# Four graph layers on one core: edge tables over 128 partitions, folded messages and ScalarE one-hots in the first layer

## Chip, cores, metric

One core of one Trainium2 chip. The metric is device time in microseconds, the median of several runs. Engines are named TensorE (PE, with weight loads as PEld), VectorE (DVE), ScalarE (ACT), GpSimd (POOL) and SyncE (SP).

## What is computed

A graph of 6250 nodes (64 features each) and 200,000 edges passes four layers, each followed by a residual and a layer norm. The change touches what prepares the edges and the first layer:

```
radial = silu(edge_attr @ w1 + b1) @ w2 + b2          # per edge 4 paths w00,w01,w10,w11 of 16x16
out0 = a*(einsum('eu,e,euw->ew', x0, sh0, w00) + einsum('eui,ei,euw->ew', x1, sh1, w11)/sqrt3)
out1 = a*(einsum('eu,ei,euw->ewi', x0, sh1, w01) + einsum('eui,e,euw->ewi', x1, sh0, w10))/sqrt3
agg  = segment_sum([out0, out1], dst) / max(deg, 1)
```

Layer 2 is a relational layer (64 edge types, 8 bases), layer 3 a normalised graph convolution, layer 4 two hops of hyperbolic message passing. They read the records that the first stages write.

## The kernel before

Everything runs on one core in phases, each a block in which every engine has its own instruction stream; semaphores tie them together. Counting semaphores (`ch.step` adds one, `ch.sync` waits for all so far, `ch.do` is both) order the operations on one engine.

**Rank stage** (`rank_phase`). Edges lie as 125 partitions x 1600 columns. For each of 49 node chunks VectorE compares, scans and copies (L230 to L232), and so gives every edge a slot in an order sorted by its destination chunk (groups of 256 slots; `SLOTS` rows in DRAM). SyncE meanwhile fills the record tables.

**Scatter stage** (`scatter_phase`). 100 blocks of 16 columns (16 x 125 edges), two buffers (`q`). SyncE loads attributes and types. VectorE makes `kinds` (L471: one-hot of the edge type), does one step of the ranking by source beside it (`beside`: in the first 50 blocks `count_node`, in the last 50 `order_node`), waits until the scatter of the block two before has left its buffer (L473 waits on `sent`), writes three fields of the record (L474 to L476), and only then tells TensorE (`typed`, L478). TensorE multiplies (L365), ScalarE applies silu (L404 to L408), VectorE makes one-hots for the degrees (L481, L483) and splits the result in bf16 parts (L489 to L492); GpSimd then sends the 16 columns to DRAM with one indirect DMA each (L345), 125 rows of 448 bytes.

**Stage and product stages**. `stage_phase` packs 16-byte records of the other order and stores them (L252). `product_phase` is the first layer: 104 blocks of 16 tiles (128 slots each). In each block:
- SyncE loads the records of the block (`load`, L719, once VectorE is done with the block two before: `rec_used`). In the first 100 blocks its queue alternates: `load` of block b, then a wait for `rcb_sent` (the other-order scatter of block b), then the load of the next 16-byte records.
- GpSimd copies indices, gathers 16 tiles of node features (L743), forms features (L752 to L759), and in the first 100 blocks scatters 16 columns of 125 16-byte records (L765).
- TensorE turns the hidden activations (L799, L801; ScalarE copies them out, L785), and per tile runs four 512-column matmuls (L809) into one of three PSUM buffers. At a block's end it first runs tiles 0 to 2 of the next block (`first_tiles`), then waits for `msg_done` and sums messages over nodes: 16 fp32 matmuls with the one-hot as weights and 64 message columns (L834, two records each in the trace, so 32).
- VectorE, per tile: two products (L873, L875) and a reduction (L882) into `red` (six groups of 16: two that make out0, one for w01, three for w10). At a block's end: reads the chunk numbers (`chunks`, register loads), adds the two out0 groups (L914), expands w01 by sh (L915), adds the w10 groups (L918), signals `msg_done`, makes the one-hot of the next block's lanes (`hots`, L866), then starts the next block's tiles. After product pair 2 it waits for `sum_done` and adds a group of sums to `acc` after each of the next eight tiles (L927).

The later stages (relation, spread, two hops) are not touched beyond table views.

## Time and profile before

| | |
|---|---|
| three runs | 24249.39, 24275.14 (median), 24309.42 us |
| profiled execution | 24266.6 us |
| its span | 24264.7 us, mean granted clock 0.635 |
| rank stage | to about 520 us |
| scatter stage | 556 (first scatter) to 3195 us |
| product stage | 3297 (first product tile) to 9820 us |
| relation, spread, hops | from 9820 us |

A stretch is read by comparing each engine's busy time with the stretch's length, then by asking what ended the idle time of the engine that is nearly full. Idle time of the others costs nothing. Start times of successive instructions on one engine tell its pace, which the busy time alone does not (0.30 us pass between two indirect DMAs). The granted clock of TensorE is 1.00 at 2.4 GHz and 0.50 at 1.2 GHz; a value between is a mix over the stretch.

### The profile page before, as it was taken

Reading aid. Unit: us, or ns where it says so; the run is one execution under the profiler, and the core shown is the slowest. Engines: PE = TensorE matmul, PEld = TensorE weight load, DVE = VectorE, ACT = ScalarE, POOL = GpSimd, SP = SyncE. Lnnn points to the kernel's source line nnn. Section 1 sums busy time; section 2 is a strip of 40 time slices with the busy share of each in tenths; the row PEclk is TensorE's granted clock in tenths of the full one; section 3 lists DMA queues with packets and bytes.
Section 4 is the critical chain, followed back from the end, with each engine's and each line's share of the span. In section 5 each row is a group of like instructions: output and inputs, shape, how many; then the busy total and the mean of one; then the engine's idle time right before and its main releaser. Section 6 shows DMA issues by size and latency. Waiting matters only on the chain. (4 is left out here: it accounts for less than half of the span.)

```text
span 24264.7 us, 210564 instructions
## 1 busy us (share of the span) xinstructions
PE 10179.1 (42%) x47565; PEld 6740.3 (28%) x47566; DVE 15200.1 (63%) x25611; ACT 3264.2 (13%) x8142; POOL 13008.2 (54%) x12678
## 2 busy tenths in 40 slices
PE   0332245555555555566663333223333332333323
PEld 0332222222222222222223333222223231223222
DVE  7555579999999999666661111245555554555556
ACT  0111000000000000000000000022322232322223
POOL 0888866666666666455542666344344424344442
PEclk9999975555555555788885555555555555555555
DMA  4332211111111111111120111411111122111112
GB/s 177 70 68 62 60 38 25 25 23 25 25 24 23 25 25 25 21 22 22 22 17 12 23 23 23 38 45 46 46 47 48 43 36 53 46 48 48 43 46 41
DMA packets 1151522, 957.56 MB, mean 39 GB/s; under 512 B 803963, under 2 KB 920315, under 8 KB 1150739
## 3 DMA queue, kind: packets, MB, share of 16 engines
q0 software_dynamic: 419904, 437.84, 10.3%
q1 hardware_dynamic: 730960, 512.22, 8.1%
q8 instruction: 257, 4.21, 0.1%
q14 instruction: 401, 3.28, 0.0%
HBM read 734.68 MB, written 210.63 MB: 39 GB/s over the span
## 5 line engine op out<-in xcount | busy, mean ns | idle before, releaser
L1541 POOL DMA_INDIRECT tail<-ball,h_idx x3328 | 3346.4, 1006 | 5165.3 <-DVEq L1911 3571.5
L809 PE MATMUL p_rad<-w_stack,hid_t 99*128 99x512 bf16 (+1 forms) x6656 | 2890.4, 591 | 2453.8 <-DVEq L900 1091.0
L1572 PE MATMUL h_sum<-head,h_hot 128*128 128x64 f32 x6656 | 1466.2, 380 | 4883.7 <-ACT head L1627 2839.0
L882 DVE TENSOR_REDUCE red<-prod 128x96 f32<-128x1536 f32 x1664 | 2896.7, 1741 | 3.5
L1572 PEld LDWEIGHTS h_sum<-head,h_hot 128*128 128x128 f32 x6656 | 1438.9, 306 | 4938.5 <-issue 4936.6
L345 POOL DMA_INDIRECT rec_a<-rec,slot x1600 | 2152.0, 1345 | 520.0 <-issue 513.0
L765 POOL DMA_INDIRECT rec_b<-l_rcb x1600 | 2082.3, 1301 | 570.6 <-issue 514.3
L1185 POOL DMA_INDIRECT l_xg<-h_tab,l_idx x1664 | 1569.9, 943 | 1324.2 <-ACT l_idx L1170 496.0
L1007 POOL DMA_INDIRECT l_xg<-x_tab,l_idx x1664 | 1570.1, 944 | 1302.6 <-DVE l_idx L1072 684.2
L1021 PE MATMUL l_sum<-outer,l_hot 128*128 128x512 f32 x3328 | 1849.0, 712 | 999.0 <-issue 379.8
L809 PEld LDWEIGHTS p_rad<-w_stack,hid_t 99*128 99x128 bf16 (+1 forms) x6656 | 781.2, 131 | 4211.1 <-issue 4162.9
L743 POOL DMA_INDIRECT l_xg<-in_x,l_idx x1664 | 1577.8, 948 | 524.6 <-issue 475.5
L873 DVE TENSOR_TENSOR prod<-p_rad,feat 128x768 f32<-128x768 f32 x1664 | 1576.8, 948 | 87.2 <-PE p_rad L809 45.7
L875 DVE TENSOR_TENSOR prod<-p_rad,feat 128x768 f32<-128x768 f32 x1664 | 1572.8, 945 | 0.0
L1197 PE MATMUL l_sum<-l_xg,l_hot 128*128 128x64 f32 x3328 | 769.7, 396 | 1668.1 <-issue 1310.8
L365 PE MATMUL p_all<-w_all,kinds 97*125 97x40 f32 x3200 | 691.1, 409 | 1790.7 <-DVEq L478 1790.7
L664 DVE TENSOR_TENSOR acc_nodes<-acc_nodes,l_sum 128x64 f32 x832 | 183.6, 221 | 1898.9 <-remote 1476.5
L1685 DVE TENSOR_TENSOR h_hot<-h_row,h_ends 128x1024 f32<-128x1024 f32 x260 | 318.3, 1224 | 1606.3 <-remote 1339.3
L1021 PEld LDWEIGHTS l_sum<-outer,l_hot 128*128 128x128 f32 x3328 | 720.3, 227 | 2127.0 <-issue 2126.3
L1557 PE MATMUL h_head<-ball_parts,hot_t 128*128 x9984 | 1012.8, 256 | 623.4 <-issue 612.0
L785 ACT ACTIVATE hid_t<-l_turn 96x1024 bf16<-96x1024 bf16 x416 | 423.9, 1019 | 6187.8 <-PE l_turn L801 2364.3
L1056 DVE TENSOR_TENSOR outer<-l_pcoef,l_xg 128x1024 f32<-128x1024 f32 x832 | 1016.1, 1221 | 379.9 <-issue 283.8
(399 smaller groups left out, 19000.2 us busy)
## 6 DMA issues: line engine op xcount, KB each, us to landing
hot_t<-rows_l SPq DMA_DIRECT2D x208, 512.0 KB
rec_a<-fill SPq DMA_DIRECT2D x128, 728.0 KB, 19.5
l_rec<-rec_a SPq DMA_DIRECT2D x104, 896.0 KB, 4.9
rhot_t<-rows_r SPq DMA_DIRECT2D x208, 384.0 KB
tail<-ball,h_idx POOLq DMA_INDIRECT x3328
t<-in_type SPq DMA_DIRECT2D x100, 500.0 KB
l_xg<-in_x,l_idx POOLq DMA_INDIRECT x1664
l_xg<-x_tab,l_idx POOLq DMA_INDIRECT x1664
```

The costliest lines, as they stand in the source:

```text
L345: pool.indirect_dma_start(rec_a[:, :], bass.IndirectOffsetOnAxis(ap=slot[q][:, j:j + 1], axis=0), rec[q][:, j, :], None).then_inc(sent[q], 16)
L743: pool.indirect_dma_start(xg[q][:, j, :], None, x[:, :], bass.IndirectOffsetOnAxis(ap=idx[q][:, j:j + 1], axis=0)).then_inc(gathered[q], 16)
L765: pool.indirect_dma_start(rec_b[:, :], bass.IndirectOffsetOnAxis(ap=rcb[q][:, j, 3:4].bitcast(U32), axis=0), rcb[q][:, j, :], None).then_i ...
L809: ins = pe.matmul(p_rad[j % 3][:, h * 512:(h + 1) * 512], hid_t[j // 4 % 2][0:K3 + 3 * (1 - i), j % 4, i, :], w_stack[i][0:K3 + 3 * (1 - i ...
L873: ch.step(dve.tensor_tensor(o[:, 0:48, :].rearrange("p (a w) u -> p a w u", a=3), w[:, 0:3], bc(f[:, j, 0:3, :].unsqueeze(2), [P, 3, MUL, ...
L875: ch.step(dve.tensor_tensor(o[:, 48:96, :].rearrange("p (w i) u -> p w i u", i=3), bc(w[:, 3].unsqueeze(2), [P, MUL, 3, MUL]), bc(f[:, j, ...
L882: ch.step(dve.tensor_reduce(red[:, j, :], prod[j % 3][:, :, :], AX, ALU.add))
L1007: pool.indirect_dma_start(xg[u][:, j, :], None, table[:, :], bass.IndirectOffsetOnAxis(ap=idx[u][:, j:j + 1], axis=0)).then_inc(gathered[u ...
L1021: ins = pe.matmul(p_sum[k % 4][:, :], hot[q][:, 2 * k + j, :], outer[k % 3][:, j, :, :].rearrange("p b d -> p (b d)"), start=(j == 0), sto ...
L1185: pool.indirect_dma_start(xg[u][:, j, :], None, table[:, :], bass.IndirectOffsetOnAxis(ap=idx[u][:, j:j + 1], axis=0)).then_inc(gathered[u ...
L1541: pool.indirect_dma_start(tg[q][:, j, :], None, table[:, :], bass.IndirectOffsetOnAxis(ap=idx[q][:, j:j + 1], axis=0)).then_inc(gathered[q ...
L1572: ins = pe.matmul(p_sum[u % 2][:, j % BT // 2, :], hot[j // HP8 % 3][:, j % HP8, :], hg[:, j, 0:D], start=(j % 2 == 0), stop=(j % 2 == 1))
```

## The change

1. Edge tables lie over 128 partitions, 1600 columns each; the 4800 surplus edges carry node number 6400, which no chunk matches, and their own slots behind the tables (`DUMP`), made by an iota where a memset stood. All instructions that had 125 partitions have 128; the counts of blocks and DMAs stay.
2. In the scatter stage `typed` is signalled right after `kinds`, ahead of `beside`.
3. The w2 paths are reordered, so that out0's second group lies beside the w10 groups in `red`: one 64-column matmul reads `red` itself, and a second one with the same weights adds the 48 columns of the w01 message. The addition L918 goes. `red` is doubled.
4. `hots` leaves VectorE: ScalarE makes the one-hot by 16 `Abs(lane - column)` and one `Relu(1 - ...)`, after its second copy of the block. Record loads also wait for `hot_done`, TensorE's sums too.
5. The chunk numbers are read beside the last two tiles.
6. SyncE loads records one pair of blocks ahead of the waits for `rcb_sent`.

No line of the hop phase is in the diff.

```diff
-EP = 125
-ET = E // EP
+EP = P
+ET = 1600
+EPAD = EP * ET - E
+PAD_NODE = (NC + 1) * P
...
+DUMP = dict(base=SLOTS + 1 - E, channel_multiplier=ET, allow_small_or_imprecise_dtypes=True)
...
+            pool.iota(acc[:, :], [[1, ET]], **DUMP).then_inc(iota_done, 1)
...
-            dve.wait_ge(iota_done, 3)
+            dve.wait_ge(iota_done, 4)
...
-                ch.step(dve.memset(acc[:, :], 0.0))
...
+            pool.iota(order[:, :], [[1, ET]], **DUMP).then_inc(dumped, 1)
...
-                ch.step(dve.memset(order[:, :], 0.0))
+                dve.wait_ge(dumped, 1)
...
-                    ch.step(dve.tensor_scalar(kinds[q][0:NREL1, :], ...))
+                    ch.do(dve.tensor_scalar(kinds[q][0:NREL1, :], ...))
+                    dve.sem_inc(typed, 1)
                     beside(it * 2 + (q - first))
                     dve.wait_ge(sent[q], it * (16 * C) + 16)
...
                     ch.step(dve.tensor_copy(slot[q][:, :], g["slot"][0][:, cols]))
-                    ch.sync()
-                    dve.sem_inc(typed, 1)
...
-        red = sb("red", [P, BT, 96])
-        msg = sb("msg", [P, BT, D])
+        red = [sb(f"red{q}", [P, BT, 96]) for q in range(2)]
+        msg = sb("msg", [P, BT, 3 * MUL])
...
             def load(it, q):
                 b = it * 2 + q
                 sp.wait_ge(rec_used, b + 1)
+                sp.wait_ge(hot_done, b + 1)
...
+            for q in range(2):
+                load(0, q)
             with sp.Fori(0, SB // 2 - 1) as it:
                 for q in range(2):
-                    load(it, q)
+                    load(it + 1, q)
                     sp.wait_ge(rcb_sent[q], it * (16 * BT) + 16 * BT)
...
+            def hots(b, q, it):
+                hold(act, turn, rec_in[q], it * 16 + 16)
+                hold(act, turn, sum_done, b + 1)
+                for j in range(BT):
+                    ins = act.activation(hot[q][:, j, :], g["row"][:, :], ACT.Abs, scale=-1.0, bias=rec[q][:, j, R_LANE:R_LANE + 1])
+                ins.then_inc(away, 1)
+                hold(act, turn, away, b + 1)
+                act.activation(hot[q][:, :, :], hot[q][:, :, :], ACT.Relu, scale=-1.0, bias=g["ones"][:, 0:1]).then_inc(hot_done, 1)
...
+                    for k in range(BT // 4):
+                        hold(act, turn, turned, b * (BT // 4) + k + 1)
+                        hold(act, turn, rad_done, b * BT + 4 * k + 1)
+                        act.activation(hid_t[k % 2][0:K3, :, :, :], p_turn[:, :, :, :], ACT.Copy).then_inc(kept, 1)
+                        if k == 1:
+                            hots(b, q, it)
...
                 hold(pe, turn, msg_done, b + 1)
+                hold(pe, turn, hot_done, b + 1 + SEED)
                 hold(pe, turn, added, b + 1)
                 for j in range(BT):
-                    ins = pe.matmul(p_sum[:, j // 2, :], hot[q][:, j, :], msg[:, j, :], start=(j % 2 == 0), stop=(j % 2 == 1))
+                    pe.matmul(p_sum[:, j // 2, :], hot[q][:, j, :], red[q][:, j, 2 * MUL:6 * MUL], start=(j % 2 == 0), stop=False)
+                    ins = pe.matmul(p_sum[:, j // 2, MUL:D], hot[q][:, j, :], msg[:, j, :], start=False, stop=(j % 2 == 1))
...
+                    if j >= BT - BG // PACK:
+                        chunk.extend(chunks(dve, g["map"][0], b * (BG // PACK) + (j - (BT - BG // PACK))))
-                reduce(BT - 1, 0)
-                chunk = [c for w in range(BG // PACK) for c in chunks(dve, g["map"][0], b * (BG // PACK) + w)]
+                reduce(BT - 1, q, 0)
                 ch.sync()
...
-                ch.step(dve.tensor_tensor(msg[:, :, 0:MUL], red[:, :, 0:MUL], red[:, :, MUL:2 * MUL], ALU.add))
-                ch.do(dve.tensor_tensor(m1, bc(red[:, :, 32:48].unsqueeze(3), ...), ...))
+                ch.step(dve.tensor_tensor(m1, bc(red[q][:, :, MUL:2 * MUL].unsqueeze(3), ...), ...))
+                ch.do(dve.tensor_tensor(red[q][:, :, 2 * MUL:3 * MUL], red[q][:, :, 2 * MUL:3 * MUL], red[q][:, :, 0:MUL], ALU.add))
                 dve.sem_inc(rec_used, 1)
-                ch.do(dve.tensor_tensor(msg[:, :, MUL:D], msg[:, :, MUL:D], red[:, :, 48:96], ALU.add))
                 dve.sem_inc(msg_done, 1)
-                if left:
-                    hots(1 - q, it + q)
```

Not shown: the same reordering in GpSimd's feature lines and in the scaling of w2 (two instructions become four), views cut to `SLOTS` rows, nine semaphores of the scatter stage that are now shared with later stages and cleared after it, and the padding on the host.

## Rows read from the trace of the kernel before

**Rows 1.** Windows: scatter stage in halves, product stage. Busy us (xcount) by engine, clock, DMA.
```profile
556.10:1837.50 1281.40, 433.60 (x3340) 424.86 (x3340) 656.08 (x746) 146.28 (x234) 1029.34 (x828) 1.00 0.33 69
1866.00:3195.50 1329.50, 379.27 (x2944) 374.44 (x2944) 771.53 (x692) 129.40 (x207) 1099.02 (x757) 1.00 0.29 60
3297.00:9820.00 6523.00, 3856.75 (x13282) 1834.12 (x13280) 6297.19 (x6236) 421.89 (x414) 4340.03 (x4380) 0.55 0.13 24
```
**Rows 2.** Lines L345 and L743 by source: duration in ns, min/median/max.
```profile
L345 POOL DMA_INDIRECT rec_a<-rec,slot x1600: 1172/1180/4018, 556.2 to 3194.2; - x178
...
L743 POOL DMA_INDIRECT l_xg<-in_x,l_idx x1664: 940/944/1000, 3266.4 to 9709.6; - x185
```
**Rows 3.** Timeline of GpSimd in a scatter block: start us, length us.
```profile
2016.55 1.18 POOL L345 DMA_INDIRECT rec_a<-rec,slot  x1 [0.30 <-issue]
2018.03 1.18 POOL L345 DMA_INDIRECT rec_a<-rec,slot  x1 [0.30 <-issue]
```
**Rows 4.** Waits of VectorE in the scatter stage: total us, times, longest.
```profile
DVE rec L474 <- DMA rec_a<-rec,slot: 652.0, 96, 7.5
```
**Rows 5.** DMA queue of GpSimd, packets and MB: window of 16 scatters, window of 32 gathers.
```profile
q0 software_dynamic: 1024, 0.91, 14.2%
...
q0 software_dynamic: 1024, 1.05, 10.0%
```
**Rows 6.** Timeline of VectorE around the end of a product block.
```profile
5049.69 3.53 DVE L882 TENSOR_REDUCE red<-prod 128x96 f32<-128x1536 f32 x2
5054.31 0.89 DVE L914 TENSOR_TENSOR msg<-red 128x256 f32<-128x256 f32 x1 [1.08 <-issue]
...
5056.21 0.96 DVE L918 TENSOR_TENSOR msg<-msg,red 128x768 f32<-128x768 f32 x1
5057.41 2.29 DVE L866 TENSOR_TENSOR l_hot<-row,l_rec 128x2048 f32<-128x2048 f32 x1 [0.24 <-DVE msg L918]
5059.62 0.95 DVE L873 TENSOR_TENSOR prod<-p_rad,feat 128x768 f32<-128x768 f32 x1
...
5068.26 0.95 DVE L873 TENSOR_TENSOR prod<-p_rad,feat 128x768 f32<-128x768 f32 x1
```
**Rows 7.** Groups of GpSimd, product stage: busy us, mean ns | idle us before.
```profile
L765 POOL DMA_INDIRECT rec_b<-l_rcb x1599 | 2081.0, 1301 | 569.4 <-issue 513.1 <-POOL feat L759 56.3
...
L738 POOL CAST l_idx<-l_rec 128x16 uint32<-128x16 f32 x103 | 20.9, 203 | 786.8 <-DMA l_rec<-rec_a 786.8
```
**Rows 8.** Timeline of TensorE: tiles and sums of that block, sums of a later one.
```profile
5052.49 3.50 PE L809 MATMUL p_rad<-w_stack,hid_t 99*128 99x512 bf16 x8
5057.52 5.58 PE L834 MATMUL l_sum<-msg,l_hot 128*128 128x64 f32 x32 [1.53 <-DVEq L919]
...
5244.32 3.76 PE L834 MATMUL l_sum<-msg,l_hot 128*128 128x64 f32 x32 [0.47 <-DVEq L919]
```
**Rows 9.** Windows of two bursts of sums (L834): busy of PE, of PEld, clock.
```profile
4619.00:4626.00 7.00, 6.86 (x32) 6.89 (x32) 0.50 0.04 1
5244.20:5248.00 3.80, 3.68 (x32) 3.65 (x32) 1.00 0.04 1
```
**Rows 10.** Windows of TensorE, 1.4 us ahead of seven successive bursts (three shown).
```profile
5866.70:5868.10 1.40, 0.00 (x0) 1.00 0.00 0
...
6178.30:6179.70 1.40, 0.23 (x1) 0.50 0.00 0
6240.70:6242.10 1.40, 0.00 (x0) 1.00 0.00 0
```
**Rows 11.** Groups of ScalarE in the later stages.
```profile
L1604 ACT ACTIVATE h_hot<-row,h_lanes 128x128 f32<-128x128 f32 x1200 | 364.3, 385 | 0.0
...
L1607 ACT ACTIVATE h_hot<-h_hot,h_one 128x1024 f32<-128x1024 f32 x150 | 172.2, 1148 | 18.8 <-ACT h_hot L1604 0.4
```
**Rows 12.** Timeline of VectorE in the rank stage and where the product stage begins.
```profile
27.71 1.39 DVE L191 MEMSET acc<- 125x1600 f32 x1 [0.28 <-issue]
...
3238.98 0.23 DVE L844 CAST l_ident_b<-ident 128x128 bf16<-128x128 f32 x1 [25.82 <-PEq L239]
```

More of the change, by code:

```diff
@@ L307, in scatter_phase @@
         sent = [sem(f"sent{q}") for q in range(2)]
-        ready = sem("s_ready")
-        chain_s = sem("s_chain")
-        typed = sem("typed")
-        hots = sem("hots")
-        edges_done = sem("edges_done")
-        deg_done = sem("deg_done")
-        acted = sem("acted")
-        split = sem("split")
-        turn = sem("s_turn")
+        again = shared(g, ["h_" + n for n in ("row_ready", "chain", "picked", "hot_done", "taken", "sum_done", "relu_done", "scaled", "turn")])
+        ready, chain_s, typed, hots, edges_done, deg_done, acted, split, turn = again
+        ctx.callback(clear_shared, nc, again)
         block = ctx.enter_context(nc.Block())
@@ L703, in product_phase @@
                                      "rec_used", "w_done", "turn", "chain", "pool_chain", "feat_done", "w_split", "w_stacked", "added"))
+        away, hot_done = sem("l0_away"), sem("l0_hot_done")
         block = ctx.enter_context(nc.Block())
-        ra = rec_a.rearrange("(n p k) r -> p n (k r)", p=P, k=2)
+        ra = rec_a[0:SLOTS, :].rearrange("(n p k) r -> p n (k r)", p=P, k=2)
         @block.sync
@@ L848, in _ @@
             dve.wait_ge(loaded, 32)
-            ch.step(dve.tensor_scalar(w2s[:, 0:MUL * MUL], w2s[:, 0:MUL * MUL], alpha, None, ALU.mult))
-            ch.step(dve.tensor_scalar(w2s[:, MUL * MUL:COLS], w2s[:, MUL * MUL:COLS], alpha * 3.0 ** -0.5, None, ALU.mult))
+            for a in range(4):
+                path = slice(a * MUL * MUL, (a + 1) * MUL * MUL)
+                ch.step(dve.tensor_scalar(w2s[:, path], w2s[:, path], alpha if a == 2 else alpha * 3.0 ** -0.5, None, ALU.mult))
             ch.sync()
@@ L858, in _ @@
             dve.sem_inc(w_done, 1)
-            lane3 = bc(g["row"][:, :].unsqueeze(1), [P, BT, P])
             dve.sem_inc(tile_done, 3)
             dve.sem_inc(rec_used, SEED)
-            def hots(q, trip):
-                dve.wait_ge(rec_in[q], trip * 16 + 16)
-                ch.step(dve.tensor_tensor(hot[q][:, :, :], lane3, bc(rec[q][:, :, R_LANE:R_LANE + 1], [P, BT, P]), ALU.is_equal))
             def products(b, q, j):
@@ L937, in body @@
                 ch.restart()
-            hots(0, 0)
             first_tiles(0, 0)
```

68 lines of the change are left out of this document (36 added, 32 removed).

## Prediction

> **What bounds the kernel now.** I read the windows by stage first. In the scatter stage GpSimd looks 80% busy (1029.34 of 1281.40 us, 1099.02 of 1329.50) and VectorE about half [rows 1]; the timeline shows why GpSimd is nevertheless full: one indirect DMA starts 1.48 us after the other, 1.18 of it busy, 0.30 the gap that every pair has [rows 3]. VectorE waits 6.8 us a block (652.0/96) for GpSimd's DMAs to leave the buffer [rows 4]. So GpSimd's 1600 issues set this stage. In the product stage VectorE is busy 6297 of 6523 us, at a TensorE clock of 0.55 [rows 1]. 6523/104 gives 62.7 us a block. GpSimd's own cycle there is nearly as long: 16 scatters at 1.301+0.30 and more idle, 2081.0+569.4 us in all, or 25.7 a block, 16 gathers at 0.944+0.30 (19.9), 7.6 waiting for the record load (786.8/103), and features [rows 2, 7]. VectorE is the bound, with GpSimd close behind.
>
> **Scatter stage.** Both scatters take 125 rows. L345 has a median of 1180 ns, the 128-row gather L743 one of 944 [rows 2]. The queue shows what differs: 16 scatters put out 1024 packets, 64 each; 32 gathers put out 1024, 32 each [rows 5]. The length of an issue thus seems to follow the packets, which the count of 125 makes worse, and not the direction. Bounds for a 128-row scatter: 1180 ns (no gain) and 944. I take 944, the nearest row in shape. 1600 x 0.236 = 378 us off a chain that GpSimd sets. Cover for the rest: GpSimd's block falls from about 24.8 (1281.40/51.75 blocks of 16) to 21.0 in the first half and from 28.1 to 24.3 in the second; VectorE's own work is 12.7 and 16.3 a block, so it still waits. The early `typed` takes about 7 us of TensorE's matmuls out of VectorE's later wait for ScalarE, but VectorE afterwards waits for the buffer anyway: 0. If GpSimd were no longer the bound it would be worth up to 4 us a block. The added wait in `ch.do` holds up `beside` by 0.1 us, under the same cover. Products of the later scatter L765 gain the same 3.8 us a block, on GpSimd alone.
>
> **Small parts.** Two memsets of 1.39 us plus 0.28 idle leave the rank stage, one the scatter stage [rows 12]: -5. Each iota (no row of that size; between a memset's 1.4 and 4 us) runs on GpSimd before anyone waits for it: 0. The store of the 16-byte records keeps VectorE idle for 25.82 us ahead of the product stage [rows 12]. Bounds: no gain and nearly all of it; I take -12, the middle. Two more scaling instructions and the cleared semaphores: +1. Extra pad rows: 2.4% more bytes, 0. Sum -16, so that with the scatter -394 stand ahead of the product stage. What the Trainium skill says here (DMA: Bandwidth & Descriptors, the section on why a semaphore is incremented by 16): the number of engines is the largest divisor up to 16, so 5 for 125 partitions and 16 for 128. By it alone the store would shrink to 5/16, 8 us, and the small parts would be -22.
>
> **Product stage, VectorE.** From the start of L918 to the first product of the next block 3.41 us pass (5056.21 to 5059.62): the addition and the one-hot, with their waits. All of it goes. The 1.08 us of idle time ahead of L914 is register loads; they move beside two reductions of 1.77 us, which hide them. L914 and L915 keep their shapes and only swap. So -4.5 us a block [rows 6], 104 x 4.5 = -468 us, if nothing else comes last.
>
> **Product stage, the queues passed.** ScalarE gets 16 x 0.385 + 2 x 1.148 = 8.5 us a block [rows 11], after its second copy, and is busy 4 us of 62 now [rows 1]; the copy queued behind is due at tile 8, some 14 us later: 0. SyncE's record load waits for `rec_used` ahead of the small load; that one is due a block later: 0. GpSimd loses its 7.6 us of waiting for records and 3.8 in scatters, so its cycle falls to about 51: it stays out of the way of a 58 us block.
>
> **Product stage, TensorE: the cost.** A block's sums go from 32 records to 64, for the same weights are loaded again for 48 columns. Count from the end of the last products (5049.69 = 0). TensorE finishes tile 2 of the next block at 6.3 (5052.49+3.50). Today `msg_done` comes at 7.5, the sums start at 7.83 after 1.53 us of idle [rows 8], and product 3 of the next block, which needs them and tile 3, starts at 18.6. In the changed kernel VectorE finishes messages at 5.4 (9.93-4.5) and wants tile 3 at 5.4+8.64 = 14.1 [rows 6]. The sums start at 6.3. A burst of 32 takes 6.86 us with the clock at 0.50 and 3.68 at 1.00 [rows 9]. For the 48-column half I take 7/8 (loading 128 and twice 48 against 128 and twice 64); bounds are a half and the whole. Then 64 records last 12.9 us low, 6.9 high. Tile 3 adds 1.8 us low (3.50/2), so it ends at 21.0 or, high, 14.1 to 15.0. Stall of VectorE: 7.0 us low, about 0.4 high.
>
> **Which clock.** Today most bursts run low. But just ahead of them, while TensorE idles, the clock stands at 1.00, or partly so, in six of seven blocks (1.00 in the first and the last, 0.50 in the one exception) [rows 10]; tiles 0 to 2 have raised it, and it is lost in the idle 1.5 us. Where that gap was only 0.47 us, the whole burst ran at 1.00 [rows 8, 9]. The change takes the gap away, so I expect the high level in six of seven blocks: stall 6/7 x 0.4 + 1/7 x 7.0 = 1.35 us. Net -(4.5-1.35) x 104 = -328 us.
>
> **Sum.** 24266.6 - 394 - 328 = 23545; I predict 23540 us. This is against the profiled execution's own time, which lies 9 us below the median of the three, 0.04%, so the median is not treated apart. A measurement of this kernel can tell about 0.3%, 73 us, from no change.
>
> **Rivals.**
> - A, the forecast: 50%. Own range 23440 to 23680.
> - B, no stall at all: the sums always run high, and GpSimd's features no longer fall on the message operations (L914 lasted 0.89 us in the block shown). 24266.6-394-468 = 23405, and some 50 us less if each block also wins 0.5: 23355. Against it: one gap of seven at 0.50. The Trainium skill has a rule for this (TensorE: Matmul & The Clock Gate, Part 1): sustained activity releases the throttle. By that rule all long bursts would be fast and B holds; the burst at 4619 us, 6.86 us without a gap and low throughout, speaks against it. 19%.
> - C, the sums run low in every block: stall 7.0, net +2.5 x 104 = +260, so 24133. For it: most bursts today. 9%.
> - D, a scatter costs 1180 ns whatever its rows (no 128-row scatter is in the trace): 23540+378 = 23918. 14%.
> - E, slower: TensorE's sums become the wait of every block. They start no earlier than today (7.83), the 48-column half costs as much as the other, all low: 7.83+13.7+1.8 = 23.3, a stall of 9.2 us. Product +489, total 24362. It decides once the stall passes 4.5+394/104 = 8.3 us. Against it: messages are ready 2 us earlier. 4%.
> - F, it doesn't do what it says: the record load still comes late and scatters stay at 1.18, so GpSimd's cycle holds the block at about 62 us and only the small parts remain: 24250. 4%.
>
> **How the numbers follow.** The time is A's. The range 23300 to 23940 holds A, B and D; left out are C, E and F with 17%, and a little at the edges. Faster by over 0.3%: A to D less their tails, 0.91. Within 0.3%: F and a part of C, 0.05. Slower: E, 0.04.
>
> **What the profile of the changed kernel would show.** L345's successor at a median near 944 ns and 32 packets each, the scatter stage about 378 us shorter; if the median stays at 1180, D. First products of successive blocks 59.5 us apart; 58.2 would be B, 65 C. `hots` on ScalarE, no idle ahead of the message operations, no wait of GpSimd's index copy for the record load. In TensorE's bursts of 64, a length near 7 us in most blocks with the clock at 1.00; lengths near 13 us followed by a wait of VectorE for p_rad would prove the clock argument wrong, and a wait at the first addition to `acc` comes from the same place. Later stages should keep their lengths to within some us.

## The result and the profile after

The changed kernel takes 24408.47 us (median of 8 runs, 24370.39 to 24449.47) against 24274.1 us (8 runs, 24249.39 to 24309.42): a ratio of 1.0055, with a 95% interval of 1.0044 to 1.0066. It is slower by 0.55%, where 3% faster was forecast. The profiled execution took 24446.01 us, its span is 24444.2.

From the start of each stage's first instruction to that of its last, in us, before and after:

```
stage                    before   after   difference   forecast
rank                      518.8   506.7    -12          -3
scatter                  2672.5  2649.1    -23        -378
order records, store       39.1    19.0    -20         -12
product                  6581.7  6841.3   +260        -328
two hop stages           8451.1  8414.5    -37           0
```

The hop stages were not touched; the sixteen later versions, which leave them alone too, have 8306 to 8457 us there, so this is how executions differ. The forecast's two large terms are what failed. First the windows of the three stages, as in [rows 1].

```profile
542.00:1836.00 1294.00, 437.91 (x3112) 432.77 (x3113) 576.90 (x682) 136.55 (x219) 778.26 (x776) 1.00 0.27 65
1864.00:3160.00 1296.00, 430.10 (x3210) 415.67 (x3210) 834.97 (x765) 140.66 (x225) 1018.03 (x803) 1.00 0.27 66
3240.00:10024.00 6784.00, 3747.26 (x16610) 1907.91 (x16608) 5942.44 (x6028) 1109.24 (x2165) 3770.13 (x4380) 0.60 0.10 23
```

In the first half GpSimd fell from 1029 us of 1281 to 778 of 1294: it has become idle, and the half has not become shorter. The second half did become shorter. VectorE lost 355 us of work in the product stage (6297 to 5942) and the stage is longer. So neither engine that I held for the bound is the bound any more.

**The scatter, by source** (duration min/median/max, as in [rows 2]) was forecast at 944 ns and is 969, its pace 1.27 us where [rows 3] has 1.48, with 32 packets each. The waits of VectorE in the first half (total us, times, longest) say who took the gain: the wait for the scatters was 357.9 us, 49 times, in the same half before ([rows 4] has the whole stage) and is 140.6 now, and one put down to "remote", 403.5 us, is new.

```profile
L343 POOL DMA_INDIRECT rec_a<-rec,slot x1600: 965/969/4037, 542.0 to 3158.7; - x178
```

```profile
DVE ohl L478 <- remote: 403.5, 20, 22.8
DVE rec L473 <- DMA rec_a<-rec,slot: 140.6, 24, 6.5
```

The timeline of VectorE shows such a wait: `kinds` made and `typed` signalled at 984.3, then 22.5 us before the one-hots L478, which wait for `deg_done`.

```profile
983.00 1.28 DVE L469 TENSOR_SCALAR kinds<-t,lane 64x2048 f32<-64x2048 int32 x1 [0.71 <-issue]
984.53 1.88 DVE L426 TENSOR_SCALAR_CACHE_REDUCE s_mask<-high,row 128x1600 f32<-128x1600 f32 x1 [0.26 <-DVE kinds L469]
...
992.19 0.18 DVE L473 TENSOR_SCALAR rec<-node 128x16 f32 x1 [5.77 <-DMA rec_a<-rec,slot]
...
992.46 0.16 DVE L475 COPY slot<-slots 128x16 uint32 x1
1015.14 2.29 DVE L478 TENSOR_TENSOR ohl<-s_row,low 128x2048 bf16<-128x2048 f32 x1 [22.52 <-remote]
```

The timeline of TensorE in the same 36 us explains it. The degree matmuls L369 have their records at 979, the matmuls of the next block start at 984.97 and run as before for 10 records, and then come one by one, their starts 0.70 us or a multiple of it apart. In the kernel before, all 32 took 6.5 us from the first start to the last in every block.

```profile
979.10 1.49 PE L369 MATMUL p_deg<-ohh,ohl 128*128 128x49 bf16 x32 [1.40 <-issue]
984.97 2.33 PE L363 MATMUL p_all<-w_all,kinds 97*128 97x40 f32 x10 [4.38 <-issue]
987.63 0.23 PE L363 MATMUL p_all<-w_all,kinds 97*128 97x40 f32 x1 [0.33 <-issue]
988.35 0.22 PE L363 MATMUL p_all<-w_all,kinds 97*128 97x40 f32 x1 [0.49 <-issue]
989.07 0.23 PE L363 MATMUL p_all<-w_all,kinds 97*128 97x40 f32 x1 [0.50 <-issue]
...
994.71 0.23 PE L363 MATMUL p_all<-w_all,kinds 97*128 97x40 f32 x1 [1.91 <-issue]
997.55 0.22 PE L363 MATMUL p_all<-w_all,kinds 97*128 97x40 f32 x1 [2.62 <-issue]
...
1015.11 0.45 PE L363 MATMUL p_all<-w_all,kinds 97*128 97x40 f32 x2 [1.18 <-issue]
```

The trace also records when a semaphore was updated. `deg_done` for those degree matmuls came at 1015.12, 34.5 us after their last record; `edges_done` came at 1015.58. The record of a matmul is thus no proof that its signal is out. Blocks go in pairs, TensorE's matmuls starting 14.3 us after the last block's and then some 39: 26.8 us a block instead of 24.6.

**The second half has the same pace and no such steps.** There `beside` is a comparison, a scan and a copy (L430 to L432) in place of one comparison that counts. The timelines of GpSimd, VectorE and TensorE in one block:

```profile
2046.70 3.31 POOL L343 DMA_INDIRECT rec_a<-rec,slot  x1 [0.30 <-issue]
```

```profile
2045.68 3.55 DVE L431 TENSOR_TENSOR_SCAN s_run<-ones_et,s_offs,s_mask 128x1600 f32<-128x1600 f32 x1
```

```profile
2044.85 7.02 PE L363 MATMUL p_all<-w_all,kinds 97*128 97x40 f32 x32 [2.82 <-DVEq L470]
```

While VectorE does this work and makes `kinds`, four scatters in a row take 1.5 to 3.3 us each, and TensorE's 32 records run through in 7.0 us. I read from it that the slower scatters spare TensorE there; no run takes the scan away to test it.

**The product stage.** Mean time from one tile's products to the next (blocks 20 to 94), tile 0 to 1, 1 to 2 and so on, and from the last tile to the next block:

```
        0-1   1-2   2-3   3-4   4-5   5-6   6-7   7-8   8-9 ...  end    block
before  1.73  3.39  3.52  3.52  3.52  3.52  3.52  3.52  3.52    11.71   62.5
after   1.74  3.39  4.69  3.77  5.13  5.97  4.95  3.55  3.52     7.01   64.9
```

The work at the end is down by 4.70 us, as forecast (4.5). Step 2-3, the wait for the sums and tile 3, is up by 1.17 (forecast 1.35). Then 5.8 us are lost in steps 3 to 8, where nothing was forecast. Groups of the product stage (busy, mean ns | idle before, what ended it), as in [rows 7]:

```profile
L888 DVE TENSOR_TENSOR prod<-p_rad,feat 128x768 f32<-128x768 f32 x1662 | 1580.2, 951 | 725.6 <-remote 504.7 <-PE p_rad L827 109.5 <-issue 52.6
...
L744 POOL DMA_INDIRECT l_xg<-in_x,l_idx x1648 | 1562.4, 948 | 517.9 <-issue 471.0 <-POOL lane_a L741 46.9
L766 POOL DMA_INDIRECT rec_b<-l_rcb x1599 | 1550.6, 970 | 557.5 <-issue 457.3 <-POOL feat L760 100.2
...
L739 POOL CAST l_idx<-l_rec 128x16 uint32<-128x16 f32 x103 | 20.9, 203 | 1631.9 <-DMA l_rec<-rec_a 1631.9
```

The 504.7 us of "remote" ahead of L888 are most of the loss. L739's idle time, 786.8 before and 1631.9 now, says that GpSimd has time to spare. The timeline of VectorE in a block:

```profile
6001.28 0.96 DVE L931 TENSOR_TENSOR msg<-red,l_rec 128x768 f32<-128x768 f32 x1
6002.16 0.42 DVE L933 TENSOR_TENSOR red<-red 128x256 f32<-128x256 f32 x1
6002.93 0.96 DVE L888 TENSOR_TENSOR prod<-p_rad,feat 128x768 f32<-128x768 f32 x1 [0.35 <-DVE red L933]
...
6012.45 0.96 DVE L888 TENSOR_TENSOR prod<-p_rad,feat 128x768 f32<-128x768 f32 x1 [0.80 <-PE p_rad L827]
...
6020.40 0.96 DVE L888 TENSOR_TENSOR prod<-p_rad,feat 128x768 f32<-128x768 f32 x1 [0.82 <-PE p_rad L827]
...
6023.80 0.21 DVE L941 TENSOR_TENSOR acc_nodes<-acc_nodes,l_sum 128x64 f32 x1
6027.46 0.96 DVE L888 TENSOR_TENSOR prod<-p_rad,feat 128x768 f32<-128x768 f32 x1 [3.46 <-remote]
```

TensorE over the same time, with tiles 3 and 4 in the first record, then 5, 6 and 7:

```profile
6011.07 1.90 PE L827 MATMUL p_rad<-w_stack,hid_t 99*128 99x512 bf16 x8
...
6013.25 1.03 PE L827 MATMUL p_rad<-w_stack,hid_t 99*128 99x512 bf16 x4
6014.47 1.02 PE L827 MATMUL p_rad<-w_stack,hid_t 99*128 99x512 bf16 x4 [0.20 <-issue]
6017.99 1.86 PE L827 MATMUL p_rad<-w_stack,hid_t 99*128 99x512 bf16 x4 [2.49 <-issue]
```

VectorE's products at 6027.46 are those of tile 6, whose records end at 6015.5. They start 0.02 us behind an update of `rad_done` at 6027.44. In blocks 20 to 94 of the kernel before none of 1067 recorded updates of `rad_done` came more than 0.5 us behind the end of a tile's record; here 309 of 997 do, by up to 7.4 us. The records themselves keep their pace in this stage: 5 starts of TensorE's in these 75 blocks lie 0.70 or 1.40 us behind the one before. Only the signals are late. The gathers run from 5.9 to 24.7 us into each block, under turns, tiles 0 to 8 and sums; in the kernel before they ran from 30.3 to 49.1.

**What went as forecast.** VectorE's wait ahead of the product stage is 9.58 us against 25.82 [rows 12]:

```profile
3183.76 0.23 DVE L864 CAST l_ident_b<-ident 128x128 bf16<-128x128 f32 x1 [9.58 <-PEq L242]
```

The Trainium skill's rule (DMA: Bandwidth & Descriptors, why a semaphore is incremented by 16) gave 5/16 of it, 8.1 us; the trace has 1.5 us more, so it agrees in the main. The sums run as the clock argument had it. Window of one burst:

```profile
6003.90:6011.10 7.20, 6.39 (x32) 4.80 (x31) 0.99 0.48 136
```

64 records in 7.1 us at a clock of 0.99. Of the 104 bursts 92 lasted about 7.0 us from first to last start, 10 about 13.3; I had said six of seven, 6.9 and 12.9.

### The profile page after: what moved, and what is told of

Read it like the earlier page. It is cut to its first block and busy times, and to the rows that moved or that the text cites. A ratio compares the mean times of both kernels' runs of the same rounds, so it can differ in the third digit from the quotient of the medians.

```text
span 24444.2 us, 219467 instructions
## 1 busy us (share of the span) xinstructions
PE 10177.7 (42%) x50893; PEld 6874.9 (28%) x50894; DVE 14802.8 (61%) x25402; ACT 3958.2 (16%) x9910; POOL 12123.0 (50%) x12680
## 5 line engine op out<-in xcount | busy, mean ns | idle before, releaser
L827 PE MATMUL p_rad<-w_stack,hid_t 99*128 99x512 bf16 (+1 forms) x6656 | 2674.8, 553 | 3033.0 <-DVEq L924 1066.2
L343 POOL DMA_INDIRECT rec_a<-rec,slot x1600 | 1817.6, 1136 | 829.2 <-issue 823.8
L888 DVE TENSOR_TENSOR prod<-p_rad,feat 128x768 f32<-128x768 f32 x1664 | 1582.1, 951 | 768.1 <-remote 504.7
L827 PEld LDWEIGHTS p_rad<-w_stack,hid_t 99*128 99x128 bf16 (+1 forms) x6656 | 719.2, 122 | 4655.7 <-issue 4522.6
L766 POOL DMA_INDIRECT rec_b<-l_rcb x1600 | 1551.7, 970 | 558.6 <-issue 457.3
L1210 PEld LDWEIGHTS l_sum<-l_xg,l_hot 128*128 128x128 f32 x3328 | 760.0, 324 | 1678.6 <-issue 1677.6
```

The lines of the kernel that those rows point to most:

```text
L343: pool.indirect_dma_start(rec_a[:, :], bass.IndirectOffsetOnAxis(ap=slot[q][:, j:j + 1], axis=0), rec[q][:, j, :], None).then_inc(sent[q], 16)
L766: pool.indirect_dma_start(rec_b[:, :], bass.IndirectOffsetOnAxis(ap=rcb[q][:, j, 3:4].bitcast(U32), axis=0), rcb[q][:, j, :], None).then_i ...
L827: ins = pe.matmul(p_rad[j % 3][:, h * 512:(h + 1) * 512], hid_t[j // 4 % 2][0:K3 + 3 * (1 - i), j % 4, i, :], w_stack[i][0:K3 + 3 * (1 - i ...
L888: ch.step(dve.tensor_tensor(o[:, 0:48, :].rearrange("p (a w) u -> p a w u", a=3), w[:, 0:3], bc(f[:, j, 0:3, :].unsqueeze(2), [P, 3, MUL, ...
```

## The experiments

Each was run once, but for those with an interval. They ran on several chips, on which the kernel before took 24172 to 24371 us, so stages and blocks are compared, not single totals. A "lag" is what was seen above: TensorE's signals late, VectorE waiting.

**Undo one part each.** 125 partitions; kinds signalled late and one-hots on VectorE; loads late; one sum matmul a tile.

```
k1:  -EP = P          +EP = 125
k2:  -sem_inc(typed) behind kinds   +behind the copies;   -Abs, Relu on ScalarE   +is_equal on VectorE behind msg_done
k3:  -load(it + 1, q)               +load(it, q), no loads ahead of the loop
k4:  -matmul(... red[q][:, j, 32:96] ...); matmul(... msg ...)   +matmul(... red[q][:, j, 32:96] ...)
     +red[q][:, :, 48:96] += msg
```

> The changed kernel with edges over 125 partitions again (EP = 125, no pad edges), all else kept. Seen in the changed kernel: TensorE's completion signals come up to 35 us after its last matmul record in every second block of the first half of the scatter stage (pairs of blocks 14.4 and 38.6 us apart), and up to 13 us late in tiles 5 to 8 of each product block. Theory R (rows): this lag comes from the 128-row transfers over 16 DMA engines; then both blocks of a pair are 24 to 25 us long again in the scatter stage, its time 2672 us or less. Theory S (stream): the lag comes when TensorE is handed its next matmuls early, whatever the rows; then pairs stay uneven, the scatter stage takes 2640 us or more with L343's median back at 1180 ns. In the product stage R has the lag shrink only if the 16-byte records' scatter matters (it does not run then), so both have about 65.2 us a block.

> Two stages, two edits. Scatter stage: typed signalled late, after the copies, as in the kernel before, with 128 partitions kept. Theory S (the early signal makes TensorE's lag): no burst of L363 longer than 7 us, first half 21 to 22 us a block, second half about 25, stage about 2330 to 2400 us. Theory R (128 rows make it): pairs stay 14 and 38 us apart, about 2650 us. Product stage: the one-hots back on VectorE as one instruction, early record loads kept. VectorE then has 2.3 us more of its own. If ScalarE's part in the one-hots makes the lag, tiles 5 to 7 fall back to 3.5 us a step and the block is about 61 to 62 us; if it does not, the steps stay at 5 to 6 us and the block is 66 to 68.

> Record loads of the product stage in the old place, behind the wait for rcb_sent, all else as in the changed kernel; the scatter stage is untouched and should repeat (about 2649 us). Theory G (gathers): TensorE lags while GpSimd's gathers run in the first 25 us of a block, ahead of tiles 5 to 8; with the load late the gathers go back to 30 us and later, tile steps 4 to 8 fall to 3.5 us, block about 59.7 to 61 us. Theory T (the doubled sums with what follows them): the lag stays where it is, 65 us a block. If it moves with the gathers to tiles 8 to 13, G again.

> The changed kernel with one 64-column matmul a tile in the sums again and the third message addition (red plus msg, 128x768) back on VectorE. Theory T (the doubled sums make TensorE lag): the lag at tiles 5 to 8 goes, steps 3.5 us, block about 59.6 to 60.5 us (VectorE pays some 1.2 us for the addition). Theory G (gathers ahead of tiles 5 to 8): lag stays, block 65 to 66 us. Scatter stage untouched, about 2649 us.

Measured, with the kernels before and after beside them (scatter: us a block in each half; product: steps, block; gathers: us into the block):

```
        first  second | 2-3   3-4   4-5   5-6   6-7   7-8   end    block  gathers
before  24.6   28.2   | 3.52  3.52  3.52  3.52  3.52  3.52  11.71  62.5   30.3-49.1
after   26.8   25.3   | 4.69  3.77  5.13  5.97  4.95  3.55   7.01  64.9    5.9-24.7
k1      25.0   28.7   | 4.69  3.78  4.67  5.74  5.27  3.62   6.99  64.6    5.8-24.6
k2      26.8   25.3   | 4.53  3.86  4.06  4.92  4.19  3.59   9.41  64.4    3.8-22.6
k3      27.1   25.3   | 5.10  3.91  4.82  5.83  5.08  3.52   7.03  65.1    5.8-24.6
k4      27.3   25.3   | 3.72  3.52  3.58  4.70  5.06  3.58   8.57  62.6    4.9-23.7
```

k1 cleans the scatter stage, and takes back the gain of its second half. k2 shows that the early `typed` is not the cause. k3 didn't do what it was for: the record load waited for `rcb_sent` again, but the scatters now end 54 us into the block, so the gathers stayed where they were. In k4 the lag is smaller and later, not gone. Its block is 2.3 us shorter than the changed kernel's, so the second matmul cost more than the addition that it saved. No part undone removes the lag of the product stage; all of them have the gathers early. Theory T fell, theory G was not yet tested.

**Move the gathers.** GpSimd gets one more wait.

```
 ch.sync()
+hold(pool, turn, tile_done, b * BT + (3 + 8))
 for j in range(BT):
     pool.indirect_dma_start(xg[q][:, j, :], None, x[:, :],
...
-dve.sem_inc(tile_done, 3)
+dve.sem_inc(tile_done, 3 + BT)      (TensorE's values + BT as well; k5b: EP = 125 too)
```

> The changed kernel with one more wait on GpSimd: the gathers of a block start only once VectorE has been through 8 tiles of the block before (about 28 us into it; in the changed kernel they start at 5.9), everything else kept. The runs before showed that TensorE falls behind in the first 28 us of a block whatever was undone in the one-hots, the loads or the sums, always while the 16 gathers run; in the kernel before they ran 30 to 49 us into the block and nothing lagged. Theory G (a train of 128-row indirect DMAs that meets the dense part of TensorE's work, turns, tile 0 to 3 and the sums, makes the lag): tile steps 4 to 8 back at 3.5 us; but the 128-row scatters now end some 16 us into the next block and may bring a lag of their own: 59.7 us a block if scatters don't count, 61 to 66 if they do. Theory M (messages and doubled sums make it by themselves): steps stay at 4.7 to 6, block 65.

> The same gate on the gathers, and edges over 125 partitions again, so that the scatters that now reach into the dense part of TensorE's work have 125 rows. Theory G with rows (128-row trains disturb, 125-row ones don't): no lag anywhere in the product stage, block 59.5 to 60 us, product stage about 6240 us; scatter stage as in k1, 2685 us. If trains of 125 rows disturb as well, the block is as in k5a. Theory M: 65.

k5b: steps 3.52 from tile 3 on, block 60.0 us, product stage 6228 us from first to last product against 6763 in the changed kernel; 23881.58 us in one run beside 24172.07. Its groups:

```profile
L767 POOL DMA_INDIRECT rec_b<-l_rcb x1599 | 1906.2, 1192 | 570.2 <-issue 512.2 <-POOL feat L761 56.5 <-DMA l_rec<-rec_a 1.5
L889 DVE TENSOR_TENSOR prod<-p_rad,feat 128x768 f32<-128x768 f32 x1662 | 1580.9, 951 | 149.9 <-DVE acc_nodes L942 49.2 <-PE p_rad L828 44.5 <-DVE red L934 36.1
...
L745 POOL DMA_INDIRECT l_xg<-in_x,l_idx x1648 | 1562.6, 948 | 1245.3 <-DVEq L916 773.6 <-issue 470.8 <-POOL lane_a L741 0.9
```

L889 waits 149.9 us where L888 waited 725.6. In k5a, as far as this stage goes, only the rows of the small scatters differ, which now run on into the next block. All the lag is back, in one place: step 2-3 is 14.56 us, the block 69.0, more than either theory had. The first addition to `acc`, which waits for the sums, in the timeline of VectorE:

```profile
6038.57 1.74 DVE L898 TENSOR_REDUCE red<-prod 128x96 f32<-128x1536 f32 x1
6050.75 0.22 DVE L942 TENSOR_TENSOR acc_nodes<-acc_nodes,l_sum 128x64 f32 x1 [10.44 <-remote]
6050.88 0.95 DVE L889 TENSOR_TENSOR prod<-p_rad,feat 128x768 f32<-128x768 f32 x1
```

So a train of GpSimd's DMAs over the dense part of TensorE's work makes the lag, gathers or scatters, if they have 128 rows. Over its even part (a tile's 8 records in 3.5 us) the same gathers harm nothing. That held for the kernel before too: gathers late, and the scatters over its sums of 125 rows.

**Supply after a branch?** TensorE's loop of the scatter stage unrolled to ten blocks.

> The changed kernel with TensorE's loop of the scatter stage unrolled to ten blocks an iteration in place of two; the same instructions in the same order. In the changed kernel each slow burst of L363 stood in the first block after the loop's branch back (steps 39.3 us after it, 14.3 after the other). Theory I (supply of instructions after a branch): four of five slow blocks go, first half 21 to 23 us a block instead of 26.8, second half 25.1, stage about 2400 us. Theory O (the lag comes from the DMA train alone, wherever the branch is): slow blocks stay every second one, 26.8 us a block. If longer straight code starves all the more: over 27.

First half 27.5 us a block, pairs of 15.1 and 38 to 40: theory I fell. The DMA queues speak against a supply from memory as well: of the two that carry instructions, one (q8) moves nothing between 545 and 1810 us in the changed kernel, the other one packet.

```profile
q14 instruction: 1, 0.01, 0.0%
```

(The product stage of k6, untouched, came out at 63.4 us a block instead of 64.9; I have no explanation for that.)

**The first part alone.**

```
-typed, product stage as in the changed kernel
+as in the kernel before; 128 partitions, pad edges and DUMP kept
```

> The first part of the change alone: 128 partitions with pad edges; kinds signalled late, product stage as in the kernel before. Scatter stage: as in k2, 2620 us, with L343 at 969 ns. Product stage: the scatters of the 16-byte records have 128 rows and end some 20 us into the next block, over turns, first tiles and sums. Theory G with rows: a lag appears there in what was a smooth stage, block above 62.5 us by 1 to 6 us, total 24450 to 24800. Theory M (only new work of the product stage lags): block 62.5 us, total 24200 to 24260.

24078.68 us in one run beside 24172.07. Scatter stage 26.2 and 25.3 us a block; product 63.1, with the gathers at 2.7 to 21.5 and a lag of 1.0 us at step 6-7. That is less than theory G's 1 to 6 us a block, and the total is below what either theory had. Even the product stage as it was has moved its gathers forward, since the scatters got shorter. In the scatter stage it is now the degree matmuls that come one by one:

```profile
1040.25 7.02 PE L363 MATMUL p_all<-w_all,kinds 97*128 97x40 f32 x32 [12.49 <-issue]
...
1048.07 0.20 PE L369 MATMUL p_deg<-ohh,ohl 128*128 128x49 bf16 x1 [0.59 <-issue]
1048.77 0.26 PE L369 MATMUL p_deg<-ohh,ohl 128*128 128x49 bf16 x2 [0.50 <-issue]
...
1061.39 0.81 PE L369 MATMUL p_deg<-ohh,ohl 128*128 128x49 bf16 x15 [1.20 <-issue]
```

SyncE's queue does the same just then. Its own records (start, length, kind), raw, for one trip of its loop:

```
1040.151 0.016 ALU_OP            1041.622 0.014 DMA_DIRECT2D
1040.181 0.014 FUSED_REGOPS      1042.337 0.756 MOVE
1040.907 0.700 MOVE              1043.795 0.016 DMA_DIRECT2D
```

From 1040.181 to the second DMA are 3.6 us; the same instructions 21 us later take 0.5. TensorE's arithmetic is not what slows SyncE: both queues go on at one instruction in 0.70 us. VectorE, ScalarE and GpSimd have no more such gaps than in the kernel before.

**How many rows, and how much work of TensorE.** Rows of the record scatters (k8, k13) and TensorE's matmuls (k9) varied over ranges of blocks.

```
k8, k13:  -rec[q][:, j, :]   +rec[q][0:rows, j, :]   (slot the same)
k9:       -range(C), range(2)   +range(n_all), range(n_deg)
```

> The changed kernel with the rows of each record scatter varied over the first half of the scatter stage, 128 partitions of edges kept: blocks 0 to 7 scatter 128 rows; 8 to 17 128 rows with a small memset behind each, which slows the issues; 18 to 27 120 rows; 28 to 37 112 rows; 38 to 49 125 rows; second half 128. With 120 or 112 rows the records of the last 8 or 16 partitions are left out. Theory G with rows (only transfers spread over many DMA engines disturb TensorE): pairs of 14 and 38 us with 128, 120 and 112 rows, even 24.6 us with 125. Theory P (the pace of the issues disturbs, 1.27 us against 1.48): the paced blocks are even at 24 to 25 us with 128 rows too. Theory N (exactly 128 rows): only those blocks are uneven, 112 and 120 rows take 21 us.

> The changed kernel with TensorE's work varied over the first half of the scatter stage, scatters of 128 rows throughout: blocks 0 to 7 all of it; 8 to 17 no degree matmuls (left out); 18 to 27 4 of 16 matmuls of L363 (the others' records left out); 28 to 37 degree matmuls for one of the two kinds (the other left out); 38 to 49 all. Theory D (the dense burst of degree matmuls, 64 records in 1.3 us, is what falls behind during a train of 128-row scatters): without it the blocks are even at 21 us, with half of it in between, and with fewer L363 matmuls as uneven as now. Theory L (the L363 matmuls are what is slow): with 4 of 16 of them the long step falls from 38 to 22 us or less and leaving out the degrees changes little. If the lag is set by GpSimd's train alone, all segments stay at 14 and 38.

> The changed kernel with other row counts of the record scatters in the first half of the scatter stage: blocks 0 to 7 128, 8 to 17 127, 18 to 27 126, 28 to 37 96, 38 to 49 64 (with 96 and 64 the records of the other partitions are left out). Theory G with rows: the disturbance goes by how the count divides, so 96 and 64 (16 divides both) stay uneven, 126 (14) too, and 127 (a prime, 1) is even but slow to issue. Theory P (pace): the disturbance goes with the pace alone; 96 and 64 issue fastest, so they are the most uneven, 126 and 127 are uneven if their pace is under 1.4 us and even if not. A count whose pace is near 1.27 and whose blocks are even speaks for G against P.

> The changed kernel with a GpSimd memset of growing width behind each 128-row record scatter in the first half of the scatter stage: blocks 0 to 7 none, 8 to 17 128 columns, 18 to 27 384, 28 to 37 768, 38 to 49 1152. Theory G with rows (the split of the DMA over many engines disturbs TensorE and SyncE): TensorE's and SyncE's 0.70 us steps stay at a pace of 1.5 us and, fewer of them, beyond; a pair of blocks takes longer than twice 16 issues. Theory P (pace): at a pace of 1.49 us or slower the steps of blocks are even and the 0.70 us steps are gone, as with 125 rows.

All four by ranges, with GpSimd's pace (start to start in a train) and how many records of TensorE and SyncE start 0.70 or 1.40 us (within 0.03) after the one before, for ten blocks (other cuts of the same ranges give up to 3 more or fewer):

```
rows, pause        packets  issue us  pace us  us/block  TensorE  SyncE
125 (before)         64      1.180     1.48     24.6        0       0
125 (k8)             64      1.182     1.49     25.1        0       0
128 (after)          32      0.969     1.27     26.8       34      20
128 + 8 col. (k8)    32      0.975     1.28     26.5       17      24
120 (k8)             32      0.987     1.29     26.3       37      16
112 (k8)             32      0.933     1.24     27.7       11      19
126 (k13)            33      0.976     1.28     26.8       35      18
127 (k13)           223      2.54      2.85     72.5        0       0
96 (k13)             32      0.911     1.22     27.7       13      22
64 (k13)             32      0.897     1.20     27.6       23      21
128 + 128 col. (k12) 32      0.978     1.36     25.6       31      21
128 + 384 (k12)      32      0.978     1.58     26.7        0       3
128 + 768 (k12)      32      0.978     1.90     31.8        0       1
128 + 1152 (k12)     32      0.978     2.22     36.5        0       0
```

k8's memset was too small to slow anything (its expectation is open by it), and its other ranges could not part rows from pace: every count but 125 is both. k12 parts them: 128 rows at 1.58 us are as clean as 125 rows at 1.49, and each trip then takes its 16 issues and 1.3 us, 26.6 us in all, with even blocks. GpSimd there:

```profile
1299.41 0.75 POOL L350 MEMSET pause<- 128x768 f32 x1
1300.33 0.98 POOL L346 DMA_INDIRECT rec_a<-rec,slot  x1 [0.17 <-POOL pause L350]
```

So theory P holds and G with rows falls: 125 rows were harmless because they are slow to issue. Bytes and packets are not it either: 64 rows carry half the bytes and disturb, 127 rows put out seven times the packets of 128, in little more than twice the time, and don't. k9: without degree matmuls 25.1 us a block, with 4 of 16 of the others 26.3, with half the degrees 25.9, and with all 26.8 (blocks 0 to 7) and 27.8 (38 to 47), in pairs throughout (30 to 35 and 21.4 to 21.8); SyncE keeps its 20 or so steps in ten blocks whatever TensorE does. Less work of TensorE makes the lag smaller; none of its parts is the cause.

**Pace in the product stage.** First the gathers with 125 rows; then all 128 rows, and a memset of 384 columns behind each.

```
k14: -xg[q][:, j, :], idx[q][:, j:j + 1]   +xg[q][0:125, j, :], idx[q][0:125, j:j + 1]
k15: +hold(pool, turn, paused, b * BT + j + 1)
     +pool.memset(pause[:, :], 0.0).then_inc(paused, 1)
```

> The changed kernel with the gathers of the product stage taking 125 of their 128 rows (the node rows of the last 3 records of each tile are left out), in the same place 6 us into the block. Theory G with rows or P: TensorE's lag at tiles 3 to 8 goes, steps 3.5 us from tile 4 on, block 60 to 61 us, product stage 6230 to 6350 us against 6841. If the place of the gathers alone matters and not their rows, the block stays at 65. Scatter stage as in the changed kernel.

> The changed kernel with a GpSimd memset of 384 columns behind each gather of the product stage (in k12 that gave a pace of 1.58 us in place of 1.27); the gathers keep their 128 rows and their place some 6 us into the block. If the pace decides: tile steps 4 to 8 are 3.5 us, block 60.5 to 62 us as in k14, about 1% below the kernel before, though GpSimd does more work. If the rows decide: steps stay at 4.5 to 6, block 65 us, 0.5% slower than the kernel before.

k14 (pace 1.51): steps 3.52 from tile 3 on, block 61.5, product stage 6477 us, which is 127 above the upper end of what I expected. k15 (pace 1.55):

```profile
6009.77 1.00 POOL L746 DMA_INDIRECT l_xg<-in_x,l_idx  x1 [0.57 <-POOL lane_a L743]
6010.77 0.43 POOL L749 MEMSET l_pause<- 128x384 f32 x1
6011.37 0.98 POOL L746 DMA_INDIRECT l_xg<-in_x,l_idx  x1 [0.17 <-POOL l_pause L749]
```

Steps 3.52 again, block 61.5 us, 24153.56 us (4 runs) against 24356.37 (7 runs): 0.9922, 95% 0.9905 to 0.9938. The changed kernel was 1.0055. 16 memsets of 0.43 us a block, which compute nothing, make it 1.3% faster.

The lag is gone from steps 3 to 8 in both, but not all of its cost: step 0-1 is 2.3 us in k14 and 2.5 in k15 (1.7 in the changed kernel), step 2-3 5.8 and 5.7 (4.7 there), the end 7.7 and 7.6 (7.0 there). In k15 only 53 of the 104 bursts of sums last about 7 us, 29 last 7.5 to 13 and 22 longer; and the small scatters, still 1.28 us apart, now run to the end of the block, over the turns and first tiles of the next. Which of the two costs the 1.5 us that k5b does not have, no run here parts.

**A kernel that takes the gain.** The gate of k5a; 125 rows in the small scatters and in the first half of the scatter stage (the pads lie in partitions 125 to 127), 128 in the second; k11 with k4's single sum as well.

> Candidate: the changed kernel with the gathers of the product stage gated as in k5a; the scatters of the 16-byte records and those of the first half of the scatter stage take only the 125 partitions that hold edges (partitions 125 to 127 hold pads alone, whose records nobody reads); the second half keeps 128. Theory G with rows: first half 24.6 to 24.8 us a block, second half 25.1, scatter stage about 2500 to 2530 us; product block 60.0 us as in k5b; in all 1.7 to 2.0% below the kernel before. If 125 of 128 rows disturb as 128 do: pairs of 14 and 38 us, product block near 69, slower than before by over 1%.

> k10 with one 64-column matmul a tile in the sums and the third message addition back on VectorE (as k4). With no lag left, the sums' own length is what makes step 3 (5.6 us in k5b, 3.5 without a wait). Expected: step 3 back to 3.7 us, end of products to next block 8.6 in place of 7.0, so block 59.7 to 59.9 us, 0 to 30 us below k10 in all; if the long sums were worth more in the theory of the prediction (stall 7 us at the low clock), 100 us or more below k10.

k10: 23977.19 us (4 runs) against 24354.73 (7 runs), 0.9846 (0.9829 to 0.9862); scatter stage 25.1 and 25.3 us a block, product block 60.9, where 60.0 was expected. k11: 23763.56 (4 runs), 0.9754 (0.9737 to 0.9770). Its windows, and the wait of its products:

```profile
542.00:1800.00 1258.00, 437.52 (x3244) 422.94 (x3244) 622.39 (x718) 140.68 (x225) 1015.08 (x798) 1.00 0.33 68
1830.00:3057.00 1227.00, 401.55 (x3040) 390.89 (x3040) 789.74 (x719) 135.04 (x216) 988.41 (x783) 1.00 0.29 68
3138.00:9298.00 6160.00, 3572.84 (x13284) 1654.86 (x13284) 6023.88 (x6136) 1109.83 (x2165) 4135.81 (x4381) 0.58 0.14 25
```

```profile
L892 DVE TENSOR_TENSOR prod<-p_rad,feat 128x768 f32<-128x768 f32 x1664 | 1585.0, 953 | 147.8 <-POOLq L766 53.2 <-DVE acc_nodes L946 51.3 <-DVE red L939 21.1
```

VectorE is busy 6024 of 6160 us in the product stage, 98%. k11 gained 213 us on k10, where I expected 0 to 30: step 2-3 is 3.61 us against 6.48, the end 8.00 against 6.99, so 1.9 us a block. As between the changed kernel and k4, the doubled sums cost more than the addition that they save. k10's wait for the sums is again "remote", and 160 of its 950 recorded updates of `rad_done` in blocks 20 to 94 are over 0.5 us late, by up to 4.2, so a rest of the lag is there at a pace of 1.48. What share of the 1.9 us it has I didn't separate.

## Why the prediction was wrong

- **Scatter term, -378: the mechanism of the issue right, its effect wrong.** The packets came as said, the duration nearly (969 ns for 944, which alone takes 40 of the 378 us), and the second half gained 2.9 us a block (forecast 3.8). The first half should have gone to 21.0 and went to 26.8. The step that failed is "GpSimd's 1600 issues set this stage", taken to hold at the new pace, with what TensorE does as cover. At 1.27 us the train slows TensorE's and SyncE's queues: 26.8 us a block. In the second half VectorE's scan seems to break the train: at 2046.70 a scatter took 3.31 us, while L431 ran. The Trainium skill (SBUF — State Buffer, who interferes with whom) says that a VectorE instruction with two inputs in SBUF contends with a GpSimd instruction that reads SBUF. For the scan the trace agrees; for the subtraction L486, which has two such inputs as well, it does not: the 74 scatters that it fell on took 0.97 us in the median. The same section says that DMA never contends with a compute engine; these runs show a train of GpSimd's DMAs that slows TensorE all the same, on the side of its queue, and the measurement decides.
- **Small parts, -16:** -32 with the rank stage. The store went the way described; the rank stage lost 12 us where two memsets account for 3, and the rest I can't name.
- **VectorE, -4.5 us a block:** right, -4.70.
- **TensorE's clock and the stall of 1.35 us:** the mechanism right, the mean of 1.17 in part by luck. After the 92 high bursts step 2-3 is 3.86 us, 0.34 over 3.52 (forecast 0.4). After the low ones it is 14.8, so 11.3 over it (forecast 7.0), but they were only 10 of 104 and not one in seven. In k15, without the gathers' lag, the step after a low burst is 10.7, 7.1 over: the forecast's size. But low or mixed bursts are half of all there, so how often one runs low the prediction did not know. Rivals B (all bursts high) and C (all low) are both refuted: 10 of 104 ran low, 92 high. The Trainium skill (TensorE: Matmul & The Clock Gate, Part 1) had spoken for B.
- **"It stays out of the way of a 58 us block": the step that failed in the product stage.** I asked whether GpSimd's cycle was shorter than VectorE's, and it is. I did not ask where its DMAs would then lie. With scatters shorter and records early, the gathers moved from 30 us into the block to 6, over TensorE's dense part, and lag took 5.8 us a block, some 600 us. k5b, k14 and k15 each remove it from these steps, by place, rows and pace, and bring the block from 64.9 to 60.0, 61.5 and 61.5 us; k14 and k15 leave the rest of the change alone (k5b has 125 partitions again). The 11 us that GpSimd's cycle was to lose, which I counted as harmless, let them move.
- **Rivals.** None was this one. E's total (24362) is near the result by accident: its wait, late sums at the low clock in every block, did not happen. The sign given for C, 65 us a block, came too (64.9), by accident as well. D and F did not happen either. The likeliest case and the range were built on engines alone; a cost to TensorE from GpSimd's queue was in no term, and k7 shows that the first part of the change is enough to bring it in.

What stays open is what inside the chip the queues of TensorE and SyncE share with GpSimd's issues. The runs bound it from outside: in the scatter stage steps of 0.70 us up to a pace of 1.36 us, three at most in ten blocks at 1.48 and above, whatever the rows. The semaphore updates of the DMAs come at the pace of the issues, so the runs can't tell the two apart. All times here are of executions whose instructions were recorded; whether the recording has a part in the steps is not shown.

## What to carry to other kernels

When a change frees an engine, ask where in the cycle its work will move, not only whether it is still shorter than the bound, and give it a wait on the bounding engine's progress if the place matters. If a wait is put down to "remote", or starts end with a semaphore long after the record that should have released it, compare the times of the semaphore's updates with the records. And a faster issue is worth nothing if the engines beside it starve: try a pause before taking the speed back.

## What the runs showed of the hardware

- While GpSimd issued indirect DMAs every 1.20 to 1.36 us in the first half of the scatter stage, some of TensorE's and SyncE's records came 0.70 us or a multiple apart (11 to 37 and 16 to 24 in ten blocks with TensorE's work whole); at 1.48 us and more they hardly did (none in the scatter stage of the kernel before, 3 of SyncE's at 1.58). In the product stage of the changed kernel the signals came late while the records kept their pace.
- The length of a GpSimd scatter follows the split: 0.90 to 0.99 us with 32 or 33 packets (64, 96, 112, 120, 126, 128 rows), 1.18 with 64 (125 rows), 2.54 with 223 (127 rows).
- Matmul records can end well before the work is signalled: 34.5 us in one block of the scatter stage, up to 7.4 us in the product stage.
